# Relative attention: which queue issues the reads of the shifted scores

**Trace summary.** One profiled execution on the slowest core, in us unless ns is written; L12 is line 12 of the kernel. 1 busy time (PEld: TensorE's weight loads), 2 busy tenths in 40 slices (PEclk: granted clock), 3 DMA queues, 4 the chain that ended last, 5 costly groups with the idle time before them and its releaser, 6 DMA issues. The chain is left out here.

```text
span 1545.1 us, 28680 instructions
## 1 busy us (share of the span) xinstructions
PE 1241.0 (80%) x8778; PEld 807.9 (52%) x8778; DVE 994.4 (64%) x3482; ACT 694.8 (45%) x1589; POOL 497.5 (32%) x744
## 2 busy tenths in 40 slices
PE   7999973636899999627189887999956788689998
PEld 5788852533455555416066644566632343356665
DVE  5888867525888886584166615766746675266766
ACT  5899960115777776203025652222211667422222
POOL 3644431551655566308336541000013320100000
PEclk9999995665899999758559977999965899899999
DMA  4000004144999999432444200000013331000001
GB/s 130 2 1 0 1 14 143 31 80 140 291 285 269 266 263 238 118 67 42 124 118 103 60 3 16 16 20 15 20 41 96 89 82 33 12 11 19 16 20 38
DMA packets 138449, 128.81 MB, mean 83 GB/s; under 512 B 12393, under 2 KB 131708, under 8 KB 137820
## 3 DMA queue, kind: packets, MB, share of 16 engines
q1 hardware_dynamic: 132700, 123.15, 29.4%
q0 software_dynamic: 5632, 4.20, 2.0%
HBM read 70.27 MB, written 56.10 MB: 82 GB/s over the span
## 5 line engine op out<-in xcount | busy, mean ns | idle before, releaser
L1908 ACT ACTIVATE f_act_h<-f_ps_a 128x512 f32<-128x512 f32 x136 | 81.2, 597 | 268.0 <-PE f_ps_a L1880 267.9
L1594 DVE TENSOR_REDUCE a_nmax<-a_ps_n 128x2 f32<-128x512 f32 (+1 forms) x256 | 150.1, 617 | 64.5 <-PE a_ps_n L1400 38.1
L1528 ACT ACTIVATE a_pT<-a_ps_w 128x512 f32<-128x512 f32 (+1 forms) x256 | 135.8, 550 | 111.5 <-PE a_ps_w L1385 110.2
L1930 DVE SCALAR_TENSOR_TENSOR X<-f_ps_y,f_gate,X 128x128 f32<-128x128 f32 x544 | 153.0, 344 | 44.8 <-PE f_ps_y L1892 43.1
L1892 PEld LDWEIGHTS f_ps_y<-f_w,f_hT 128*128 128x128 f32 x1088 | 142.7, 192 | 73.2 <-issue 60.2
L1172 POOL TENSOR_SCALAR a_sneg<-a_sneg,a_nmax 128x256 f32<-128x256 f32 x128 | 125.9, 985 | 95.5 <-DVE a_nmax L1081 95.5
L1892 PE MATMUL f_ps_y<-f_w,f_hT 128*128 128x128 f32 x1088 | 145.0, 276 | 8.6 <-DVE f_hT L1922 8.6
L1880 PE MATMUL f_ps_a<-f_zT,f_w 128*128 128x512 f32 x272 | 142.8, 607 | 0.0
L1881 PE MATMUL f_ps_b<-f_zT,f_w 128*128 128x512 f32 x272 | 141.3, 602 | 0.0
L1922 DVE TENSOR_TENSOR f_hT<-f_ps_b,f_act_h 128x512 f32<-128x512 f32 x136 | 94.0, 691 | 71.9 <-PE f_ps_b L1881 62.3
L1081 DVE CUSTOM_DVE_ANT_0 a_sneg<-a_ps_n,a_shifted 128x256 f32<-128x256 f32 x256 | 97.8, 419 | 42.4 <-PE a_ps_n L758 41.7
(11 more groups left out here) (332 smaller groups left out, 2722.4 us busy)
## 6 DMA issues: line engine op xcount, KB each, us to landing
a_scr<-a_psb SPq DMA_DIRECT2D x64, 514.0 KB, 6.7
a_shifted<-a_scr SPq DMA_DIRECT2D x64, 512.0 KB, 7.2
f_w<-in_experts SPq DMA_DIRECT2D x34, 192.0 KB, 2.4
a_stacks<-a_hi SPq DMA_DIRECT2D x32, 192.0 KB, 2.3
ring_q<-a_stacks SPq DMA_DIRECT2D x32, 192.0 KB, 3.3
ring_k<-a_stacks SPq DMA_DIRECT2D x32, 192.0 KB, 4.3
a_stacks<-a_mid SPq DMA_DIRECT2D x32, 128.0 KB, 1.9
f_wd<-in_W_down SPq DMA_DIRECT2D x4, 512.0 KB
```

Source lines behind the costliest of these rows:

```text
L1528: nc.scalar.activation(pair_of(pT[:, jt, :, q0:SEQ], quad, s), bank(ps_w[s])[:, :, q0:SEQ], ACT.Exp, scale=exp_scale).then_inc(S["expd"], 1)
L1594: nc.vector.tensor_reduce(pair_columns(nmax[:, b % 2, it, :], quad, s), scores_bank(b, n)[:, :, 0:keys_of(it)], AX.X, ALU.max, negate=True ...
L1930: added = nc.vector.scalar_tensor_tensor(x, ps_y[c % 2][:, t, :], gate[:, c * CT + t, bass.ds(e + k, 1)], x, ALU.mult, ALU.add)
```

**Starting point.**

- time, median of 3 runs: 1552.95 us (1543.47 to 1553.05)
- profiled execution, its own time: 1546.79 us
- profiled execution, span: 1545.1 us
- mean granted TensorE clock: 0.855
- PE busy: 1241.0 us (80%)
- DVE busy: 994.4 us (64%)
- ACT busy: 694.8 us (45%)
- POOL busy: 497.5 us (32%)

**Task.**

```python
def _relative_shift(x):
    b, h, s, _ = x.shape
    x = jnp.pad(x, ((0, 0), (0, 0), (0, 0), (1, 0)))
    x = x.reshape(b, h, s + 1, s)
    return x[:, :, 1:, :].reshape(b, h, s, s)
...
content_score = jnp.einsum('bhsp,bhtp->bhst', q + u, k)
pos_score = jnp.einsum('bhsp,htp->bhst', q + v, pos)
pos_score = _relative_shift(pos_score)
score = (content_score + pos_score) / jnp.sqrt(jnp.float32(P))
weights = jax.nn.softmax(score, axis=-1)
out = jnp.einsum('bhst,bhtp->bhsp', weights, val)
```

**Change tried.** The reads of a quad are issued from ScalarE's stream. In the step in which ScalarE has copied the last group of a quad to `psb`, it waits for the two writes of the quad before, waits until VectorE has used the old content of that part of `shifted`, and issues the two reads. That is seven steps behind the first copy of the quad that is read, and four behind its last one. SyncE's stream holds the writes alone. Sizes, buffers and the DMAs themselves are as before.

```diff
@@ -947,6 +947,16 @@
             wait_if(act, S["r"], b)
             nc.scalar.copy(oT[:], ps_x[:, 0:SEQ]).then_inc(S["oT"], 1)
 
+        def act_read(act, b, quad):
+
+            for p in (8 * b + 2 * quad, 8 * b + 2 * quad + 1):
+                act.wait_ge(S[f"written{p % 4}"], 16 * (p // 4 + 1))
+            wait_if(act, S["nmax"], GROUPS * (b - 1) + 4 * quad + 4)
+            heads = slice(QUAD * quad, QUAD * quad + QUAD)
+            for it in range(PER):
+                of = scr[b:b + 1, heads, SEQ:SEQ * (SEQ + 1)].rearrange("a h (i j) -> (a i) h j", j=SEQ)
+                act.dma_start(shifted[:, it, heads, :], of[it * P:(it + 1) * P]).then_inc(S[f"shifted{quad}"], 16)
+
         def scalar_program(act):
             act.wait_ge(S["pos_tr"], 1)
             nc.scalar.copy(half_of(posT, 0), ps_tb[0]).then_inc(S["posT_a"], 1)
@@ -961,6 +971,9 @@
                     act_kT(act, b)
                 if is_step(g + LEAD):
                     act_psb(act, g + LEAD)
+                last, step = divmod(g + LEAD, GROUPS // QUADS)
+                if step == GROUPS // QUADS - 1 and 0 < last <= BATCH * QUADS:
+                    act_read(act, *divmod(last - 1, QUADS))
                 for b in batch_at(g, TURN_X):
                     act_xT(act, b)
                 for it in range(PER):
@@ -1190,25 +1203,12 @@
             of = scr[b:b + 1, QUAD * quad:QUAD * quad + QUAD, :].rearrange("a h (i t) -> (a i) h t", t=SEQ + 1)
             sp.dma_start(of[it * P:(it + 1) * P], psb[:, p % 4, :, :]).then_inc(S[f"written{p % 4}"], 16)
 
-        def sp_read(sp, b, quad):
-
-            for p in (8 * b + 2 * quad, 8 * b + 2 * quad + 1):
-                sp.wait_ge(S[f"written{p % 4}"], 16 * (p // 4 + 1))
-            wait_if(sp, S["nmax"], GROUPS * (b - 1) + 4 * quad + 4)
-            heads = slice(QUAD * quad, QUAD * quad + QUAD)
-            for it in range(PER):
-                of = scr[b:b + 1, heads, SEQ:SEQ * (SEQ + 1)].rearrange("a h (i j) -> (a i) h j", j=SEQ)
-                sp.dma_start(shifted[:, it, heads, :], of[it * P:(it + 1) * P]).then_inc(S[f"shifted{quad}"], 16)
-
         def sync_program(sp):
             sp_read_sums(sp, J, sums)
             sp.wait_ge(S["zeroed"], 1)
-            for q in range(BATCH * QUADS + 1):
-                if q < BATCH * QUADS:
-                    sp_write(sp, 2 * q)
-                    sp_write(sp, 2 * q + 1)
-                if q:
-                    sp_read(sp, *divmod(q - 1, QUADS))
+            for q in range(BATCH * QUADS):
+                sp_write(sp, 2 * q)
+                sp_write(sp, 2 * q + 1)
 
         NORM, TURN_X, PROJECT = -39, -35, -31
         STACK_V, TURN_V = -28, -23
```

**After the run.** Run time went up by 1.2%.

The changed kernel takes 1569.07 us (median, 1563.22 to 1570.08), the kernel before 1550.59 us in the same comparison. The ratio is 1.0122, with a 95% interval of 1.0099 to 1.0145: 18.5 us slower. The profiled execution took 1568.66 us, its span is 1566.9 us, and the mean granted clock is 0.852. In a second comparison, on another occasion and with its own runs of the kernel before, the same kernel measured 1.0183 (1.0135 to 1.0231).

What follows compares the result with a forecast made beforehand. The prediction took TensorE as the bound, with ScalarE having 6 to 7.5 us free in 30 us. Exposed issues of 12 us plus 1 to 2 us of waits made 13 us: 1553 + 13 = 1566 us, range 1550 to 1588 us.

Steps and rivals of the forecast that it cites:

- the place of the waits: SyncE's waits for writes to land, 15.8 us, move to ScalarE; most lies at the start and end of the stage.
- the two parts of the sum: In ScalarE's stream: 12 us of exposed issues and 1 to 2 us of exposed waits, together 13 us.
- TensorE is the bound, SyncE is off the path: Steady part of the stage: TensorE busy 27.6 of 30 us; SyncE mostly waits for ScalarE's copies.
- A pair of issues takes 1.54 us, 49 us in all: 32 pairs of issues move to ScalarE at SyncE's 1.54 us each: 6.2 us a sequence, 49 us over eight.
- ScalarE's load rises to 30.8 of 31.8 us a sequence, and a quarter of the 49 us shows, 12 us: Per sequence, issues raise ScalarE's load from 24.6 us; where copies and stacks fill ScalarE they show, 12 us in all.
- The waits add 1 to 2 us: Of about 15.8 us of waits for writes to land, moved to ScalarE, 1 to 2 us show.
- A hold of 1.5 us fits into the slack of the two-deep banks: TensorE's two-deep banks hide a 1.5 us hold where ScalarE is ahead, so most issues and waits should hide.
- The strongest way to the other side: Issues hold ScalarE briefly or banks hide all, and freed writes land earlier: nothing exposed, 1551 us; no separate chance.
- The opposite rival: ScalarE becomes the bound in the stage, half of the issues and waits show: 1585 us; no separate chance.
- The largest of the three chances: Whole kernel: 0.50 for within 1%, beside 0.05 for faster and 0.45 for slower by over 1%.
- an issue term: ScalarE's stream: a quarter of the 49 us of issues exposed, 12 us.
- a wait term: ScalarE's stream: 1 to 2 us exposed of the waits for writes to land.

**Why the prediction was right.**

The forecast was 1566 us, slower than before, and 1569.07 us was measured. The direction and the place of the waits were right, the sizes of the two parts of the sum were not, and that they came near the measured time together was luck.

The main cause of the 18.5 us is where ScalarE's stream waits for the landing of the writes: only four steps, of about 2 us each, behind the last copy to `psb` that those writes carry, with the two issues right behind the wait. With waits and issues together two steps later, and nothing else changed, the kernel took 1550.94 us, a ratio of 1.0018 instead of 1.0122 (each against its own runs of the kernel before). The waits alone cost 6 to 7 us (1.0044), the issues where the writes have landed about 2 us (1.0015 with both four steps later, 1.0018 with both two steps later), and the rest came from stacking them: with the waits left in place and only the issues moved two steps away from them, the ratio was 1.0030.

Point by point:

- **TensorE is the bound, SyncE is off the path.** Right as far as the runs show: before, SyncE waited 15.8 us for landings and no engine's wait was put down to the reads, and the same kind of wait costs time in ScalarE's stream.
- **A pair of issues takes 1.54 us, 49 us in all.** Right for SyncE (48.3 us for the 64 before), too high for ScalarE: there the 32 pairs sum to 36.8 us by the timeline, often 0.93 us a pair, at times over 2 us.
- **ScalarE's load rises to 30.8 of 31.8 us a sequence, and a quarter of the 49 us shows, 12 us.** This is the term that was mis-sized, with a wrong picture behind it. Issue time doesn't simply add to the load: the stream issues while ScalarE still runs what was queued. Undisturbed sequences grew from 31.81 to 32.17 us, and with the issues two steps later not at all. Issues away from the waits cost 2 us, not 12. That has a limit: with 128 issues, rows of four that took up to 3.28 us, the kernel took 1575.58 us, so a long row does show.
- **The waits add 1 to 2 us.** Too small. Alone they cost 6 to 7 us, and behind them issue time becomes lost time: in the changed kernel ScalarE had nothing running for about 13 us in front of the issues and 20 us during them, with both two steps later for 1.0 and 4.5 us. Not every long pause has a wait in it: at 441.90 us one pair took 2.68 us by itself, and ScalarE stood still for 2.54 us. Their place was right: by the time of its copy to `oT` the first sequence lost 7.6 us, the second 3.0, the sixth 6.4, the seventh 2.0.
- **A hold of 1.5 us fits into the slack of the two-deep banks.** Supported: in the calm sequences even pauses of 2.15 to 2.26 us went with only 0.36 us lost a sequence. In the sequences that lost more, ScalarE had pauses of up to 4.53 us, of which 3.4 us were the wait.
- **The strongest way to the other side, in which writes land earlier and nothing is exposed (1551 us).** The writes landed in 6.0 us in the median instead of 6.7, and the kernel was slower. In the kernel with waits and issues two steps later they landed in 7.7 us, and it came out nearly at the forecast of this rival, 1550.94 us. So the time does not follow the landings, and this outcome is what the issues give without the early waits.
- **The opposite rival, in which ScalarE becomes the bound and half of issues and waits show (1585 us).** It did not come in this form: in the calm stretches ScalarE was busy 22.2 of 30 us beside TensorE's 27.1 to 27.6. The second comparison, 27.4 us slower, came nearer to its size.
- **1566 us, slower.** The forecast of 13 us against the measured 18.5 came near by luck: an issue term 10 us too large stood in for a wait term about 5 us too small and for the stacking of the two, some 10 us, which was not in the sum. The largest of the three chances, 0.50, was on a time within 1% of before; it came out 1.2% slower.

The clock has a part. Before, the granted clock stood at 1.00 from 415 to 625 us. In the changed kernel it fell to the lower of its two levels, 1.2 GHz, several times, which made 0.89 in each of the stretches 415 to 445 and 445 to 475 us. The clearest case stands behind the pause of ScalarE of 4.53 us, in which TensorE did nothing for 4.4 us, from 589.6 to 594.0 us:

```profile
592.00:594.00 2.00, 0.00 (x0) 0.00 (x0) 0.00 (x0) 0.60 (x2) 2.00 (x3) 1.00 0.96 182
594.00:596.00 2.00, 1.95 (x14) 1.62 (x16) 0.00 (x0) 0.50 (x2) 0.06 (x1) 0.52 1.06 217
```

(a stretch, then busy time and instructions of PE, PEld, DVE, ACT and POOL, the granted clock, the DMA share and GB/s). The second sequence, with a spell of 6.8 us at the lower clock, took 34.78 us, the two behind it 32.17 us: the spell and the pauses before it go with 2.6 us. The Trainium skill, page "TensorE: Matmul & The Clock Gate", section "HAM oscillation — how this bites in real kernels", describes the same chain, from a pause of the matmuls to work at the lower clock; the trace agrees, with a granted clock of 0.52 right behind the 4.4 us. How much of the total is the clock's was not separated by a run.

What stays open: with small issues of 4 KB behind the waits the ratio was 1.0086 (1.0057 to 1.0114), with the real reads there 1.0122 in one comparison and 1.0183 in the other. The difference may be their longer issues (up to 2.3 us for one, against 1.5 us for a small one), their traffic beside the write that is waited for, or the chip. The first two intervals overlap, and no run tells these apart. Why two comparisons of the same kernel differ by 9 us is open too. The middle of the stage isn't always calm either: in the profile of the changed kernel's second comparison one middle sequence took 34.54 us.

**What to carry to other kernels.**

Moving a DMA to the stream of a compute engine moves its waits too, and here they were the dangerous part: put the issue where what it waits for has landed by the longest landing seen (9.5 us in the changed kernel and 12.3 us in the one before, not the medians of 6.0 and 6.7), or leave it on an idle engine. A short issue cost nearly nothing while the engine had instructions queued to run; right behind a wait, or in a long row, it held the engine, and what of that showed depended on the slack: pauses of 2.2 us nearly fitted, the sequences that lost time had pauses of 2.5 to 4.5 us. So read single unbroken holds against the slack of the consumer's buffers, not sums of issue time against idle time.

**What the runs showed of the hardware.**

- ScalarE's stream runs ahead of its execution. A DMA issue starts before the instructions that the program puts ahead of it have ended: an issue began at 581.55 us, while a cast ran (581.19 to 581.71 us), and ahead of it in the program stand also an ACTIVATE that began at 581.60 us and a copy from 582.09 to 582.69 us. The Trainium skill, page "Advanced Engine Details and Errata", section "Sequencer Loop", has it that the sequencer pushes engine instructions into a queue and goes on reading; the trace agrees. It gives that queue a depth of 8 for ScalarE, under "Engine Queue Depths", which no run here shows.
- The issue of a 512 KB read took 0.37 us at the least on ScalarE (0.36 us on SyncE), and the second of a pair 0.53 us or more; the longest took 2.29 us (all in the changed kernel but SyncE's, which is of the kernel before). On SyncE the second of a pair took 1.06 us in the median.
- The Trainium skill, page "DMA: Bandwidth & Descriptors", section "Issuing engines are not separate DMA queues", says that starting DMAs from several engines only saves the sequencer's time. The runs agree: with the reads in a second queue, waits and issues two steps later, the kernel took 1.0018 of the time before, with reads that landed in 6.3 us in the median instead of 7.2 and writes in 7.7 instead of 6.7; no kernel was faster for the second queue.
